# One unrolled stream in place of passes with barriers, and a new rule for pacing the sums

## What was changed

The barriers, the loop and the copies between passes go; the same steps follow each other in one written-out stream for all groups, with semaphores that count on. State buffers rotate instead of being copied. Within a pass the first layer of the new group now stands ahead of the last tile's attention of the old group, and the first tile's attention behind `l1ffn`. The gathers wait for the indices of their own tile alone. The store of group p-2 stands ahead of the load of group p+1 in SyncE's queue. PACE goes from 0.8 to 0.84, and what is due is capped at the rows looked up and at two tiles ahead of the attention; at the early lookups it is cut to 100 short of the group's first row.

```diff
-PACE = 0.8
+PACE = 0.84
+BEFORE_EARLY = 100
...
         def gather_pool(pool):
-            for n in range(GRAPHS * PER_TILE):
+            for n in range(B * PER_TILE):
                 t, k, h, half = row_of(n)
-                if n % PER_TILE == 0 and t >= 2:
-                    pool.wait_ge(LATE[2].sem, LATE[2].at(("idx", t)))
+                if n % PER_TILE == 0:
+                    pool.wait_ge(lookup[t][2].sem, lookup[t][2].at("idx"))
                 if n >= RING:
                     pool.wait_ge(sums_done, n - RING + 1)
...
-            pool.wait_ge(sums_done, GRAPHS * PER_TILE)
-            pool.dma_reset(range(ring_full[0].num, ring_full[-1].num + 1))
...
+            if t >= GRAPHS:
+                dve.wait_ge(sums_done, (t - GRAPHS + 1) * PER_TILE)
...
-        def one_pass(i, front, gather, tail):
-            parts = [(tail, "last"), (front, "l0gnn"), (front, "l0ffn"), (gather and not front, "late"),
-                     (front, "l1gnn"), (gather, 0), (front, "l1ffn"), (front, "l2gnn"),
-                     (tail, "l3gnn"), (gather, 1), (front, "search"), (gather, 2), (tail, "l3route"), (front, "early"),
-                     (tail and not front, "l3experts"), (True, "keep")]
...
-                    ch.link(nc.scalar.copy(xq_last, tok(xnT_mid, GRAPHS - 1)))
-                    nc.scalar.copy(xnT_mid, xnT)
-                    ch.link(nc.scalar.copy(adjT_old, adjT_mid))
-                    nc.scalar.copy(adjT_mid, adjT)
...
-                    def fill(n):
-                        due[0] += n * PACE
-                        sums(int(due[0]))
...
-                    sums(total)
-                    ch.link(nc.vector.tensor_copy(x_old, x_mid))
-                    nc.vector.tensor_copy(x_mid, x_cur)
-            nc.all_engine_barrier(sems_to_clear=all_sems)
-        one_pass(0, True, False, False)
-        one_pass(1, True, True, False)
-        with nc.Fori(2, GROUPS) as i:
-            one_pass(i, True, True, True)
-        one_pass(GROUPS, False, True, True)
-        one_pass(GROUPS + 1, False, False, True)
...
+        def pass_of(p):
...
+            out = []
+            out += [("l0gnn", cur)] if cur else []
+            out += [("attend", old.tiles[-1])] if old else []
+            out += [("l0ffn", cur, late[0] if late else None)] if cur else [("late", t) for t in late]
+            out += [("l1gnn", cur)] if cur else []
+            out += [("l1ffn", cur, late[1] if late[1:] else None)] if cur else []
+            out += turn(0)
+            out += [("l2gnn", cur)] if cur else []
+            out += [("l3gnn", old)] if old else []
+            out += turn(1)
+            out += [("search", cur)] if cur else []
+            out += turn(2)
+            out += [("l3route", old)] if old else []
+            out += [("early", cur, old)] if cur else [("l3experts", old)]
+            return out
...
+            @block.sync
+            def _(sp):
+                for p in range(PASSES):
+                    if p < len(groups):
...
+                        sp.dma_start(v4(x_of_group(gr)), x_d[here].rearrange("g n d -> n g d"))\
+                            .then_inc(x_in[p % 3], 16)
...
+                    if p >= 2:
...
+                        last, name = END_OF[p - 2]["l3experts"]
+                        sp.wait_ge(last.sem, last.at(name))
+                        sp.dma_start(out_d[here].rearrange("g n d -> n g d"), v4(x_of_group(gr))).then_inc(x_out, 16)
+                        sp.wait_ge(x_out, 16 * (p - 1))
...
+                def bound():
+
+                    return min(looked[0] * PER_TILE, (attended[0] + 2) * PER_TILE)
+
+                def sums(upto):
+
+                    while done[0] < min(bound(), upto):
+                        sum_dve(dve, done[0])
+                        done[0] += 1
+
+                def fill(n):
+
+                    due[0] = max(min(due[0] + n * PACE, bound()), done[0])
+                    sums(int(due[0]))
...
+                    if kind == "attend":
+                        sums((what + 1) * PER_TILE)
+                        attend_dve(dve, ch, what, fill)
+                        attended[0] += 1
...
+                    elif kind == "early":
+                        due[0] = max(min(due[0], what.first * PER_TILE - BEFORE_EARLY), done[0])
...
+                        for t in what.tiles[:2]:
+                            lookup_dve(dve, ch, fill, t, experts_step)
...
+                        for t in what.tiles[:2]:
+                            weights_dve(dve, ch, t)
+                            looked[0] += 1
```

More of the change, by code:

```diff
@@ L84, with __init__, at @@
 class Steps:
-    def __init__(self, sem, names):
+    def __init__(self, sem, names, base):
         self.sem = sem
[L89 to L94, removed]
+        self.value = {n: base + k + 1 for k, n in enumerate(names)}
+    def at(self, name):
+        return self.value[name]
+class Group:
+    def __init__(self, number, first, size):
+        self.number, self.first, self.size = number, first, size
+        self.tiles = range(first, first + size)
 def build(nc, x_d, adj_d, table_d, wbig_d, cols_d, rows_d, b2_d, out_d):
@@ L139, in R @@
             return rows[:, o:o + n]
[L142 to L151, removed]
+        x_bufs = [sb(f"x{k}", [P, T]) for k in range(3)]
+        adj_row_buf = sb("adj_row", [P, T])
+        adjT_bufs = [sb(f"adjT{k}", [P, T]) for k in range(3)]
+        xn_buf = sb("xn", [P, T])
+        xnT_buf = sb("xnT", [P, T])
+        xq_bufs = [sb(f"xq{k}", [P, T]) for k in range(2)]
         idx_cur = sb("idx_cur", [P, GRAPHS * PER_TILE], U32)
@@ L156, in build @@
         kv = sb("kv", [P, 2, HEADS, 2 * P])
[L157 to L160, removed]
+        bn_st_buf = sb("bn_st", [P, GRAPHS, 6])
+        bn_mv_buf = sb("bn_mv", [P, GRAPHS, 2])
+        std_buf = sb("std", [P, GRAPHS])
+        rstd_buf = sb("rstd", [P, GRAPHS])
         tmps = sb("tmps", [P, 7 * T])
[L162 to L170, removed]
+        buf = [tmps[:, k * T:(k + 1) * T] for k in range(7)]
+        h1pad_buf = sb("h1pad", [P, GRAPHS, P + 2 * PAD])
+        sml_buf = [sb(f"sml{k}", [P, GRAPHS, 8]) for k in range(5)]
+        idx8_buf = sb("idx8", [P, GRAPHS, 8], U32)
+        col4_buf = [sb(f"col4{k}", [P, GRAPHS]) for k in range(4)]
+        expert_wT_buf = sb("expert_wT", [8, T])
         simb = sb("simb", [P, 2, 8, P])
@@ L272, in x_of, with x_of_group, adjT_of_group, xq_of_group @@
             return ("x", e) if e < experts - 1 else "x"
[L274 to L291, removed]
+        lookup = [steps("lookup", [], ["w"], ["gap", "idx"]) for _ in range(B)]
+        attend = [steps("attend", ["q0", "q1", "k0", "k1", "s0", "s1", "pT0", "pT1", "o0", "o1", "y"],
+                        ["q0", "q1", "k0", "k1", "e0", "e1", "pT0", "pT1", "o0", "o1"],
+                        ["s0", "s1", "p0", "p1", "x"]) for _ in range(B)]
+        groups = [Group(n, sum(SIZES[:n]), size) for n, size in enumerate(SIZES)]
+        def x_of_group(gr):
+            return x_bufs[gr.number % 3][:, 0:gr.size * P]
+        def adjT_of_group(gr):
+            return adjT_bufs[gr.number % 3][:, 0:gr.size * P]
+        def xq_of_group(gr):
+            return xq_bufs[gr.number % 2][:, 0:gr.size * P]
         def v4(ap):
-            return ap.rearrange("p (g d) -> p g d", g=GRAPHS)
+            return ap.rearrange("p (g d) -> p g d", d=P)
         def tok(ap, g):
@@ L308, in link @@
                 self.eng.wait_ge(self.sem, self.n)
[L313 to L328, removed]
@@ L479, in wT_act @@
-        def wT_act(act, S):
-            Pe, A, D = S
-            act.wait_ge(Pe.sem, Pe.at("wT"))
-            nc.scalar.copy(expert_wT, ps[2][0:8, :]).then_inc(A.sem, 1)
-        def bias_pe(pe, S, which, experts):
-            Pe, A, D = S
-            for g in range(GRAPHS):
-                ins = mm(tok(ps[4], g), tok(expert_wT[0:experts, :], g), b2[0:experts, which * P:(which + 1) * P],
-                         True, True)
-            ins.then_inc(Pe.sem, 1)
-        def acc_pe(pe, S, e, b, blocks, hidden, w2, experts):
-            Pe, A, D = S
-            pe.wait_ge(A.sem, A.at(("act", e, b)))
-            if b == 0 and e >= 2:
-                pe.wait_ge(D.sem, D.at(x_of(e - 2, experts)))
-            for g in range(GRAPHS):
-                ins = mm(tok(ps[2 + e % 2], g), tok(hidden, g), w2, b == 0 and g == 0, b == blocks - 1)
-            ins.then_inc(Pe.sem, 1)
@@ L503, in experts_pe @@
-        def experts_pe(pe, S, experts, blocks, w1, w2, hidden, rhs):
-            Pe, A, D = S
-            ks = blocks_of(experts, blocks)
-            for kind, e, b in pe_order(ks):
-                n = ks.index((e, b))
-                if kind == "h":
-                    if n >= 2:
-                        pe.wait_ge(A.sem, A.at(("act", *ks[n - 2])))
-                    if rhs is not None and b == 0:
-                        pe.wait_ge(D.sem, D.at(("xe", e)))
```

(202 more changed lines are left out.)

1488 lines of the change are left out of this document (747 added, 741 removed).

## The program it belongs to

```python
    def _L2_ffn_ref(x, Wq_pk, pk_keys, Wq, keys_table, values_table, Wo):
        ...
        q = (x @ Wq).reshape(b, n, HEADS, DIM) * DIM ** (-0.5)
        kv_scores, indices = _pk(x, Wq_pk, pk_keys)       # top 16 of 128 x 128 keys, for each of 8 heads
        offsets = jnp.arange(HEADS, dtype=indices.dtype) * NUM_KV
        ind = indices + offsets[None, None, :, None]
        k = jnp.einsum('bnhk,bnhkd->bnhd', kv_scores, keys_table[ind])
        v = jnp.einsum('bnhk,bnhkd->bnhd', kv_scores, values_table[ind])
        sim = jnp.einsum('bihd,bjhd->bhij', q, k)
        ...
        return out @ Wo
    ...
    x = x + _L0_gnn_ref(_layernorm(x, axis=-1), adj, ...)
    x = x + _L0_ffn_ref(_layernorm(x, axis=-1), ...)   # mixture of 8 experts
    x = x + _L1_gnn_ref(_layernorm(x, axis=-1), adj, ...)
    x = x + _L1_ffn_ref(_layernorm(x, axis=-1), ...)   # mixture of 6 experts
    x = x + _L2_gnn_ref(_layernorm(x, axis=-1), adj, ...)
    x = x + _L2_ffn_ref(_layernorm(x, axis=-1), ...)   # the lookup above
    x = x + _L3_gnn_ref(_layernorm(x, axis=-1), adj, ...)
    x = x + _L3_ffn_ref(_layernorm(x, axis=-1), ...)   # mixture of 8 experts
    return x
```

## The kernel as it stood

| what | value |
|---|---|
| time, median of 3 runs (lowest to highest) | 10877.46 us (10876.42 to 10880.54) |
| time of the profiled execution | 10846.49 us |
| its span | 10844.6 us |
| GpSimd busy | 7780.2 us (72%), 8205 instructions |
| VectorE busy | 7695.2 us (71%) |
| TensorE busy | 4965.3 us (46%) |
| ScalarE busy | 2359.0 us (22%) |
| granted TensorE clock, mean | 0.666 |
| data moved | 1106.17 MB, mean 102 GB/s |

### Profiler output for the unedited kernel

The page is one execution under the profiler, slowest core; times in us unless marked ns, Lnnn a source line. Parts: engine busy times, 40 slices in busy tenths (PEclk is TensorE's granted clock), DMA queues, the critical chain, the costliest instruction groups (busy, mean ns, idle before and its releaser), DMA issues. The chain is left out here.

```text
span 10844.6 us, 94826 instructions
## 1 busy us (share of the span) xinstructions
PE 4965.3 (46%) x21440; PEld 3367.2 (31%) x21440; DVE 7695.2 (71%) x28283; ACT 2359.0 (22%) x4413; POOL 7780.2 (72%) x8205
## 2 busy tenths in 40 slices
PE   6432545354454535545364454535445364454205
PEld 3221333232333323323243333323333233333104
DVE  4775786777778676786777768676786777778644
ACT  2211222122222212222122222212222122222102
POOL 0577777777777777777777777777777777777774
PEclk7655667576666767667676666667667676666557
DMA  1233333333333333333333333333333333333332
GB/s 48 79 105 105 105 106 104 105 105 105 105 105 105 105 105 106 105 106 104 105 105 105 105 105 105 105 105 105 105 106 104 105 106 105 105 105 105 104 105 63
DMA packets 419804, 1106.17 MB, mean 102 GB/s; under 512 B 131897, under 2 KB 156609, under 8 KB 418754
## 3 DMA queue, kind: packets, MB, share of 16 engines
q0 software_dynamic: 393216, 1074.27, 34.5%
q1 hardware_dynamic: 25922, 24.91, 0.7%
HBM read 1094.46 MB, written 4.19 MB: 101 GB/s over the span
## 5 line engine op out<-in xcount | busy, mean ns | idle before, releaser
L1128 POOL DMA_INDIRECT ring<-in_table_dram,idx_cur x8192 | 7778.2, 949 | 2949.4 <-issue 2461.8
L1147 DVE SCALAR_TENSOR_TENSOR ps<-ring,wgt_cur,ps 128x256 f32<-128x256 f32 x7168 | 3252.9, 484 | 2115.5 <-DMA ring<-in_table_dram,idx_cur 2073.1
L348 PE MATMUL ps<-wbig,tmps 128*128 128x128 f32 (+1 forms) x8832 | 1267.3, 326 | 962.5 <-ACT tmps L968 748.2
L348 PEld LDWEIGHTS ps<-wbig,tmps 128*128 128x128 f32 (+1 forms) x8832 | 1206.6, 236 | 1561.0 <-ACT tmps L968 930.2
L348 PE MATMUL ps<-xnT,wbig 128*128 128x512 f32 (+2 forms) x1248 | 926.1, 841 | 55.6 <-ACT xnT L338 43.2
L344 PE MATMUL ps<-ident,xn 128*128 128x128 f32 x512 | 141.9, 432 | 1224.2 <-DVE xn L325 1224.2
L528 ACT ACTIVATE tmps<-ps,cols 128x512 f32<-128x512 f32 x608 | 417.8, 687 | 1064.5 <-PE ps L348 1064.5
L348 PE MATMUL ps<-xnT_mid,wbig 128*128 128x128 f32 x768 | 177.5, 425 | 854.1 <-DVE place L1012 577.6
L344 PEld LDWEIGHTS ps<-ident,xn 128*128 128x128 f32 x512 | 91.1, 216 | 1255.6 <-DVE xn L325 1251.4
L348 PEld LDWEIGHTS ps<-xnT_mid,wbig 128*128 128x128 f32 x768 | 165.8, 328 | 865.6 <-issue 853.5
L1145 DVE TENSOR_SCALAR ps<-ring,wgt_cur 128x256 f32<-128x256 f32 x512 | 238.5, 482 | 263.6 <-DMA ring<-in_table_dram,idx_cur 261.7
(11 more groups left out here) (253 smaller groups left out, 9313.2 us busy)
## 6 DMA issues: line engine op xcount, KB each, us to landing
ring<-in_table_dram,idx_cur POOLq DMA_INDIRECT x8192, 2.7
wbig<-in_wbig_dram SPq DMA_DIRECT2D x1, 10027.0 KB, 29.1
x_cur<-in_x_dram SPq DMA_DIRECT2D x16, 256.0 KB, 3.8
adj_row<-in_adj_dram SPq DMA_DIRECT2D x16, 256.0 KB, 4.4
out_dram<-x_old SPq DMA_DIRECT2D x16, 256.0 KB, 3.0
wbig<-in_wbig_dram SPq DMA_DIRECT2D x1, 1793.5 KB
cols<-in_cols_dram SPq DMA_DIRECT2D x1, 202.5 KB
rows<-in_rows_dram SPq DMA_DIRECT2D x1, 2.6 KB
```

The source lines that it names most:

```text
L348: return nc.tensor.matmul(out, lhsT, rhs, start=start, stop=stop, skip_group_check=True)
L1128: pool.indirect_dma_start(ring[:, n % RING, :], None, table_d, bass.IndirectOffsetOnAxis(idx_cur[:, c:c + 1], 0))\
L1147: nc.vector.scalar_tensor_tensor(acc, ring[:, n % RING, :], w, acc, ALU.mult, ALU.add)\
```

## Timing with the edit

New time over old: 0.9867, so faster.

| | before | changed |
|---|---|---|
| time, median of four runs (lowest to highest) | 10,876.94 us (10,872.82 to 10,880.54) | 10,732.48 us (10,729.53 to 10,736.47) |
| ratio | | 0.9867, 95% interval 0.9854 to 0.9881 |
| span of the profiled execution | 10,844.6 us | 10,730.7 us |
| first gather starts | 342.55 us | 321.51 us |
| gaps of over 5 us between gathers | 15 | 0 |

The account below looks back on a forecast made before the run. The prediction took the gather engine to bound the kernel, with 8192 indirect loads of 1.25 us. From 10,877 us it took 120 for boundaries, 32 for the start and 6 for the end: 10,719 us, range 10,685 to 10,765.

Parts of the forecast that it names:

- The path: Whole kernel: the gather engine's 8192 indirect loads at 1.25 us each, 10,240 us of a span of 10,845 us.
- its largest term: Pass boundaries: 8.03 us of idle time beyond the normal 0.30 removed at each of 15, 120 us in all.
- draining, barrier and restart: Pass boundary: the 8.03 us between last and next gather beyond the normal pause, taken as one piece.
- The start: Before the first gather: indices of one tile suffice; a lookup of some 22 us, one barrier and weights save about 32 us.
- The tail: After the last gather, where 115 us follow: a barrier less gives 6 us.
- The stream stays fed: Early lookups: about 421 of 512 sums done, some 91 gathers or 114 us remain; first lookup delivers in 44 us.
- The load of x: SyncE's queue: waits for the old group's store, under 10 us, which the ring's 30 us absorb.
- The cut at the early lookups: Pacing of sums: the hold of 100 changes at most a fraction, since each fill already brings sums up to due.

## Looking back

### Why the prediction was right

The forecast was 10,719 us in a range of 10,685 to 10,765, and the time was 10,732.5. The path was right, and so was its largest term; that the sum came within 13.5 us is in part luck. It took off 158 us for boundaries, start and tail. The traces show 140 us for these three, less 26 us for a longer period of the gathers, which is 114 us. The times fell by 144.5, because the profiled execution of the kernel before was 30 us faster than its timed ones. The 26 and the 30 us stood in no term and nearly cancel.

**The main cause: GpSimd no longer stops between groups.** The kernel is bound by 8192 gathers that start one after another every 1.25 us. In the kernel before, each of the 15 boundaries between groups held the next gather back: 13 of them took about 9.4 us from gather to gather and two 5.8 us. In the changed kernel no boundary is over the ordinary period. That is 114.6 us of the 144.5 saved. The forecast had 120 us, from one boundary read off the timeline and taken for all; it didn't see that the two boundaries outside the loop are shorter.

**What a boundary consisted of.** With the loop alone written out, the kernel before took 10,804.1 us against 10,850.9: 46.8 us for 13 loop edges, 3.6 us each. In that kernel's trace, a boundary is 5.7 us from gather to gather: the last gather has landed and is summed after 3.2 us, VectorE's two copies of the group's state take 0.8 us, and 1.7 us later the next gather starts. With only the drain of the ring put back (the last gather lands and is summed before the next one is issued), the changed kernel took 10,766.2 us, and the next gather started 0.76 us after the last sum. So, as an estimate from these figures, the drain is 2.7 us beyond the ordinary period, the copies 0.8 us, the barrier with its resets the 0.9 us that are left of the 1.7, and the loop edge 3.6 us where there is one. The forecast had the 8.0 us as one piece for "draining, barrier and restart"; the loop edge in it, its largest part, was not named, nor were the copies.

**The start: mis-sized.** The forecast was 32 us: a second lookup of 22 us that the first gather no longer waits for, 8 us of a barrier, and 2 us of weights. The first gather came 21.0 us earlier. The second lookup took 20.4 us (indices written at 318.5 and at 338.9 us), but from those indices to the first gather, weights and barrier together took 3.6 us and not 10: this boundary has no ring to drain and no loop edge, so the 8 us read in the middle of the kernel didn't hold here. And the layers in front of the lookups ended 2.5 us later than before (299.9 against 297.4 us); in another trace of the same changed kernel they ended at 298.8 us, so it isn't known how much of that is due to the change.

**The tail: not shown.** It was 4.1 us shorter in the first pair of traces (111.1 against 115.2 us), against 6 forecast. But in another trace of the same changed kernel it was 118.5 us, and in the kernel before with the loop written out 118.3 us, so two traces differ by more than the gain.

**The stream stays fed: right, but by less than said.** The forecast counted about 421 sums of a group ahead of the next early lookups, and so 91 gathers left to cover them. The program has 397 and 414 in the first two groups, then 5 more in each, up to 446. The reason for the drift is that the fill calls of a pass come to 616, and 616 x 0.84 = 517 against 512 sums. In the trace, the gathers left last 141 us at the first of these lookups and 79 us from the ninth on, where the kernel before had 105 from the second on. The first tile's indices need 45 us, so the stream holds with some 35 us to spare. The load of x, which now waits for the store of the old group, held up nothing either: no period of the stream is over 2 us.

**The cut at the early lookups does nothing.** This was forecast: each fill already brings the sums up to what is due, so the cut to 100 short of the group can only drop a fraction; from the second group on, the sums done (414 to 446) lie beyond the 412 that it aims for. With the cut gone and PACE at 0.8 but the cap kept, the kernel took 10,735.3 us against 10,721.4 on the same chip, with no gap in the stream; its gathers had a period of 1.2523 against 1.2500 us, which accounts for the 14 us.

**The cap, though, carries the unrolled form**, and the forecast didn't see that. With the old uncapped rule in the changed kernel (0.8, no cap, no cut), the time was 12,887.7 us; with 0.8 and no cut but the cap it was 10,735.3, so it is the cap that matters. What is due then runs up through the first pass, which has no sums, and nothing sets it back to zero as each pass did before; the sums are done too early, and search and lookups run while GpSimd has nothing to gather, up to 158 us at a boundary. The ring also fills and stops GpSimd inside the groups, for up to 70 us at a time.

**What the sum left out.** The gathers' period was 1.2530 us in the changed kernel's first trace and 1.2500 in the trace of before, some 24 us that stood in no term. Run again in another set of runs, the same changed kernel had 1.2500 us in its trace and took 10,721.4 us, 2 us from the forecast; the kernel before took 10,850.9, 10,869.5 and 10,876.9 us in three sets. So the period isn't fixed by the change. Compared within a set, the change saved 144.5 us and 148.1 us, and 135.6 us in the third, where the changed kernel ran with one state buffer at another address.

### What to carry to other kernels

When one engine issues equal pieces of work one after the other, take the period from start to start, multiply, and look for the periods that are longer: here 15 of 8191 periods held most of what was won. Don't take one boundary for all; a boundary inside a hardware loop and one outside it took 9.4 and 5.8 us here. And when barriers go, look for counters that they used to set back: the same pacing rule was harmless in the kernel that reset its count at each pass and cost over 2,000 us in the one that didn't.

### What the hardware showed that was not expected

- The edge of a hardware loop cost 3.6 us on GpSimd's path, measured over 13 edges: twice the 1.7 us from the end of VectorE's last copy, through the barrier of all engines and its semaphore resets, to the next gather. It isn't the same for all engines: SyncE went on 1.5 us after that copy at a loop edge and 1.0 us without one, TensorE 4.6 to 5.3 us against 1.1, GpSimd 4.9 to 5.6 us against 1.7.
- A release by semaphore, from the end of VectorE's last sum to the start of the gather that waits for it, took 0.76 us.
- The period of an indirect gather of 128 rows of 1 KB has a small spread that is constant within an execution: 1.2499 to 1.2501 us in six of the eight profiled executions, 1.2523 and 1.2530 in the other two, nearly all of the difference in the gather's duration. The reductions of the lookup on VectorE (1701 or 1702 ns) and the copies of the search on ScalarE (589 ns) had the same mean in all eight, but for 1705 ns of the reductions in the run with the uncapped pace. What sets it is open; it is worth up to some 24 us of this kernel, a sixth of what the change saved.
